# Softmax denominators by vector transposes and a spread read, padded low-rank blocks, and a two-level sum of exponentials

## What was changed

The sum over partitions is made on VectorE: `accm` is transposed in 32x32 blocks, reduced, the four partition quarters are copied side by side and reduced again, inverted and transposed to 32 x 32; a store to DRAM and a read broadcast to 128 partitions spread it. The six matmuls, the two bf16 splits and the two logarithm and exponential passes per head go. Neighbouring `pair` tiles are first added to each other in bf16, then to `acc`. The low-rank blocks of 64 rows are stored with 64 zero rows, and all multiply with 128 rows. FILL is spread evenly over the tiles, and the load of operand 6 stands behind the last head's spread.

```diff
-for _t in (5, 6, 18, *range(22, 60, 3)):
+for _t in (22, 30, 38, 46, 54, 60):
     FILL[_t] = 0
-for _t, _n in ((1, 2), (2, 3), (3, 4), (8, 3), (13, 3), (19, 6), (20, 2)):
+for _t, _n in ((1, 2), (2, 3), (3, 4)):
     FILL[_t] = _n
...
-        def spread_sums(j):
-            i = DEN[j]
-            t.wait_ge(s_lo, j + 1)
-            t.wait_ge(s_ex, i - 1)
-            for half in range(2):
-                a, b = half * 512, (half + 1) * 512
-                t.matmul(p_sc[i % 2][:, a:b], ones_sq[:, :], a_hi[:, a:b],
-                         start=True, stop=False)
-                t.matmul(p_sc[i % 2][:, a:b], ones_sq[:, :], a_mid[:, a:b],
-                         start=False, stop=False)
-                mm = t.matmul(p_sc[i % 2][:, a:b], ones_sq[:, :], ctxn[j % 2][:, a:b],
-                              start=False, stop=True)
-            mm.then_inc(s_sc, 1)
...
             if i == 0:
                 t.wait_ge(s_b2[p % 2], 16 * (p // 2 + 1))
-                return t.matmul(bank, b[0:64, 128:256], u_m[0:64, :], start=False, stop=True)
             if i == 3:
                 t.wait_ge(s_bd, p + 1)
-                return t.matmul(bank, b[:, 256:384], u_m[:, :], start=False, stop=True)
-            if i == 4:
-                return t.matmul(bank, b[0:64, 0:128], u_m[0:64, :], start=False, stop=True)
-            return t.matmul(bank, b[64:128, 0:128], u_m[64:128, :], start=False, stop=True)
+            n = (0, 3, 4, 6).index(i) * 128
+            return t.matmul(bank, b[:, n:n + 128], u_m[:, :], start=False, stop=True)
...
-        def reciprocal_sums(j):
-            i = DEN[j]
-            p = p_sc[i % 2][:, :]
-            s.activation(p, p, AF.Ln)._wait_ge(s_sc, i + 1).then_inc(s_ln, 1)
-            s.activation(recip[:, :], p, AF.Exp, scale=-1.0
-                         )._wait_ge(s_ln, j + 1).then_inc(s_ex, 1)
...
+        def join_pairs(j, g):
+            a, b = pair[(g - 1) % 3], pair[g % 3]
+            v.wait_ge(s_pr, 8 + 16 * j + g + 1)
+            if g == 1:
+                if j > 0:
+                    v.wait_ge(s_ac, 9 * j)
+                v.tensor_add(acc[:, :], a[:, :], b[:, :]).then_inc(s_ac, 1)
+            else:
+                v.tensor_add(b[:, :], a[:, :], b[:, :]).then_inc(s_jp, 1)
+
         def accumulate(j, g):
-            if g > 1:
-                v.wait_ge(s_ac, 16 * j + g - 1)
+            v.wait_ge(s_jp, 7 * j + g // 2)
             v.tensor_add(acc[:, :], acc[:, :], pair[g % 3][:, :]
...
+            v.transpose(recip[:, :], accm[:, :]).then_inc(s_st, 1)
...
+            v.tensor_reduce(sums[:, 0:32], recip.rearrange("p (b i) -> p b i", i=32),
+                            AX.X, ALU.add).then_inc(s_qd, 1)
...
+            for a in range(1, 4):
+                v.tensor_copy(sums[0:32, 32 * a:32 * a + 32],
+                              sums[32 * a:32 * a + 32, 0:32]).then_inc(s_qd, 1)
...
+            v.tensor_reduce(inv[0][:, :], sums[0:32, :].rearrange("p (a b) -> p b a", a=4),
+                            AX.X, ALU.add).then_inc(s_iv, 1)
...
+            v.reciprocal(inv[1][:, :], inv[0][:, :]).then_inc(s_iv, 1)
...
+            v.transpose(inv[2][:, :], inv[1][:, :]).then_inc(s_iv, 1)
...
                 if j == 31 and g == 15:
                     mask_ranks()
-                if g > 1:
+                if g % 2 == 1:
+                    join_pairs(j, g)
+                elif g > 2:
                     accumulate(j, g - 1)
+                if g == 0 and j > 0:
+                    transpose_sums(j - 1)
                 if g == 1 and j > 0:
-                    split_r1(j - 1)
+                    sum_blocks(j - 1)
+                    gather_quarters(j - 1)
                 if g == 2 and j > 0:
-                    split_lo(j - 1)
+                    sum_quarters(j - 1)
+                    invert_sums(j - 1)
+                    order_inverses(j - 1)
...
+        def spread_inverses(j):
+            sy.wait_ge(s_iv, 3 * j + 3)
+            sy.dma_start(out=inv_h.ap()[j].rearrange("(b k) -> b k", k=32),
+                         in_=inv[2][:, :]).then_inc(s_io, 16)
+            sy.wait_ge(s_io, 16 * j + 16)
+            sy.dma_start(out=recip[:, :], in_=inv_h.ap()[j:j + 1].partition_broadcast(128)
+                         ).then_inc(s_ii, 16)
+
...
         for q in (2, 3):
             o_in(0, q)
-        sy.wait_ge(s_ac, 16 * 32)
+        spread_inverses(31)
         operand(6, 0, 15)
...
-    bm = np.ascontiguousarray(np.tile(bm[:, :, [0, 1, 1]].reshape(16, 64, 384), (1, 2, 1))
-                              ).reshape(2048, 384)
+    br = f32(L0_ffn_B).T.reshape(64, 2, 16, 128).transpose(1, 2, 0, 3)
+    bm = np.zeros((16, 2, 64, 4, 128), np.float32)
+    bm[:, 0, :, 0] = bm[:, 0, :, 1] = bm[:, 1, :, 1] = br[1]
+    bm[:, 0, :, 2] = bm[:, 1, :, 3] = br[0]
+    bm = bm.reshape(2048, 512)
```

More of the change, by code:

```diff
@@ L15 @@
 AF = mybir.ActivationFunctionType
+AX = mybir.AxisListType
 ALU = mybir.AluOpType
@@ L24 @@
 ISQ = 1.0 / math.sqrt(128.0)
-T_DEN = 18
 RING = 12
@@ L107 @@
     CTX[_t] = [(0, _t - 2)]
[L110 to L116, removed]
+TILE = {(j, t): 64 * j + t for j in range(NJ) for t in range(64)}
 def build():
@@ L128, in build @@
     btb_h = nc.dram_tensor("btb", [128, 4], I32, kind="ExternalInput")
-    bm_h = nc.dram_tensor("bm", [NP * 128, 384], F32, kind="ExternalInput")
+    bm_h = nc.dram_tensor("bm", [NP * 128, 512], F32, kind="ExternalInput")
     gb_h = nc.dram_tensor("gbcol", [4, 1], F32, kind="ExternalInput")
@@ L139, in build @@
     part_h = nc.dram_tensor("part", [D, R], F32, kind="Internal")
+    inv_h = nc.dram_tensor("inverse", [NJ, R], F32, kind="Internal")
     spill_h = nc.dram_tensor("ctxspill", [128, 7 * 8192], BF16, kind="Internal")
@@ L157, in build @@
     s_sc, s_ex, s_cx, s_ev = sem("s_sc"), sem("s_ex"), sem("s_cx"), sem("s_ev")
-    s_pr, s_ac, s_ln, s_nm = sem("s_pr"), sem("s_ac"), sem("s_ln"), sem("s_nm")
+    s_pr, s_ac, s_nm = sem("s_pr"), sem("s_ac"), sem("s_nm")
     s_se, s_so, s_qs = sem("s_se"), sem("s_so"), sem("s_qs")
-    s_hi, s_r1, s_lo = sem("s_hi"), sem("s_r1"), sem("s_lo")
+    s_st, s_qd, s_iv, s_io, s_ii = sem("s_st"), sem("s_qd"), sem("s_iv"), sem("s_io"), sem("s_ii")
+    s_jp = sem("s_jp")
     s_gt, s_gv, s_um, s_cl = sem("s_gt"), sem("s_gv"), sem("s_um"), sem("s_cl")
@@ L177, in build @@
     idb = sb("idb_s", [128, 128], BF16)
-    ones_sq = sb("ones_sq", [128, 128], BF16)
+    sums = sb("sums", [128, 128], F32)
+    inv = [sb(f"inv{i}", [32, 32], F32) for i in range(3)]
     iota_s = sb("iota_s", [128, 1], F32)
@@ L195, in build @@
     bcol = sb("bcol", [128, 32], F32)
-    bt = [sb(f"bt{i}", [128, 384], BF16) for i in range(2)]
+    bt = [sb(f"bt{i}", [128, 512], BF16) for i in range(2)]
     xstk = ExitStack()
@@ L257, in build @@
     ostk.close()
-    a_hi = recip[:, 0:512].bitcast(BF16)
-    a_mid = recip[:, 512:1024].bitcast(BF16)
     gs = sinv[0:4, :]
@@ L270, in build @@
     p_tr = [p_sc[i // 2][:, (i % 2) * 512:(i % 2 + 1) * 512].bitcast(BF16) for i in range(4)]
-    last = DEN[NJ - 1] % 2
     p_f = [p_ctx[:, 0:512], p_ctx[:, 512:1024], p_q[0][:, :], p_q[1][:, :],
            p_sc[0][:, 0:512], p_sc[0][:, 512:1024], p_sc[1][:, 0:512], p_sc[1][:, 512:1024]]
-    p_o = [p_sc[1 - last][:, 0:512], p_sc[1 - last][:, 512:1024],
+    p_o = [p_sc[0][:, 0:512], p_sc[0][:, 512:1024],
            p_q[0][:, :], p_q[1][:, :], p_ctx[:, 0:512], p_ctx[:, 512:1024],
-           p_sc[last][:, 0:512], p_sc[last][:, 512:1024]]
+           p_sc[1][:, 0:512], p_sc[1][:, 512:1024]]
     KT_tile = KT[:, :].rearrange("p (c t i q) -> p c t q i", c=4, t=8, i=128)
@@ L360, in tensor_program @@
         t.wait_ge(s_idb, 16)
-        t.wait_ge(s_ms, 2)
         for r in range(5):
@@ L474, in tensor_program @@
                     f += 1
-                if tt == T_DEN and j > 0:
-                    spread_sums(j - 1)
                 if j == 31 and tt == 45:
@@ L517, in tensor_program @@
             if i == 0:
-                t.wait_ge(s_ex, DEN[31])
+                t.wait_ge(s_ex, TILE[31, 62] + 1)
                 t.wait_ge(s_um, 5)
@@ L522, in tensor_program @@
             elif i == 6:
-                t.wait_ge(s_ex, DEN[31] + 1)
+                t.wait_ge(s_ex, TILE[31, 63] + 1)
             if i in (0, 3):
@@ L526, in tensor_program @@
                 low_rank(0, i).then_inc(s_op, 1)
[L527 to L530, removed]
             else:
@@ L549, in scalar_program @@
     def scalar_program(s):
-        s.wait_ge(s_ms, 2)
+        s.wait_ge(s_ms, 1)
         for r in range(9):
@@ L619, in scalar_program @@
                     take_context(j - 1)
[L620 to L625, removed]
         take_context(31)
-        split_hi(31)
-        split_mid(31)
-        reciprocal_sums(31)
     def vector_program(v):
@@ L638, in vector_program @@
         v.memset(epsc[:, :], EPS).then_inc(s_ms, 1)
-        v.memset(ones_sq[:, :], 1.0).then_inc(s_ms, 1)
         for r in range(9):
@@ L827, in accumulate, with transpose_sums @@
```

(78 more changed lines are left out.)

## What the kernel has to compute

```python
x  = hidden                      # (2, 4096, 4096) float32
xn = (x - mean) / sqrt(var + 1e-5)
q  = rope(xn @ Wq)               # 32 heads of 128
K, V = kv_cache[block_table]     # 8 kv heads, 8192 keys of 128, each used by 4 heads
attn = softmax(q @ K.T / sqrt(128)); ctx = attn @ V
# rank-selected low-rank branch: lora_r = (xn @ A[:r].T) @ B[:, :r].T, r in (8, 16, 32, 64)
out = x + ctx @ Wo + (xn @ W.T + b) + lora_[top-1 of softmax(xn @ gate_w.T + gate_b)]
```

## Baseline

| | |
|---|---|
| median time | 3173.64 us |
| span of the profiled execution (slowest core) | 3171.3 us |
| TensorE matmul busy | 3094.6 us (98%) |
| VectorE busy | 2593.2 us (82%) |
| ScalarE busy | 2224.3 us (70%) |
| chain that ended last: TensorE's share | 92% |
| TensorE idle before the gate transposes of the last head (L440), until VectorE's `u_m` copy | 4.0 us |
| TensorE idle before the first output product (L492), until VectorE's mask product (L807) | 3.3 us |
| `accm` of the last head (L974) | starts at 2758.60 us, takes 1.24 us |
| output product starts | 2753.97 us |
| the three `xo` loads of 1,920 KB near there, issue to landing, median | 20.7 us |
| `ctxn` or `raw` store of 128 KB near there, issue to landing | 1.7 us |
| `bt` load, issue to landing | 4.0/4.7/6.7 us (min/median/max) |

### One profiled run, no edit

How to read it: one execution, slowest core, us unless ns; L and a number is a source line. 1 busy time by engine, 2 the same in 40 slices (tenths; PEclk the granted TensorE clock), 3 DMA queues, 4 the chain that set the end, 5 groups by cost and what they waited for, 6 DMA issues and landing times.

```text
span 3171.3 us, 37804 instructions; the slowest of 8 cores (3164.8 to 3171.3 us)
## 1 busy us (share of the span) xinstructions
PE 3094.6 (98%) x14179; PEld 1402.8 (44%) x14465; DVE 2593.2 (82%) x2173; ACT 2224.3 (70%) x2291; POOL 201.5 (6%) x245
## 2 busy tenths in 40 slices
PE   4999999999999999999999999999999999899999
PEld 3444444444444444444444444444444444344444
DVE  7755547999989999998999999899999998855555
ACT  6000007999999999999999999999999999600000
POOL 0000010001000100100010010001001000011110
PEclk9999999999999999999999999999999999999999
DMA  9888894014212500420241033023213302777775
GB/s 270 167 177 167 176 181 73 17 22 77 42 23 46 89 17 22 71 48 17 42 84 32 22 52 67 17 39 65 54 23 50 55 17 44 216 178 163 167 166 126
DMA packets 222206, 268.20 MB, mean 85 GB/s; under 512 B 140608, under 2 KB 156480, under 8 KB 215112
## 3 DMA queue, kind: packets, MB, share of 16 engines
q0 software_dynamic: 34704, 136.85, 26.2%
q1 hardware_dynamic: 187320, 128.90, 14.6%
HBM read 339.22 MB, written 47.58 MB: 122 GB/s over the span
## 4 chain that ended last, share of the span: by engine, by line
PE 92%; DVE 2%; ACT 2%; DMA 1%; issue 1%; SPq 1%; DVEq 0%
PE p_q L308 14%; PE p_sc L403 13%; PE p_ctx L418 13%; PE p_sc L406 13%; PE p_ctx L420 13%; PE p_sc L492 6%; PE p_sc L356 6%; PE p_ctx L492 3%; PE p_q L492 3%; PE p_q L356 3%; PE p_ctx L356 3%; ACT ex L616 1%; DVE acc L827 1%; DMA xr<-x 1%; ACT xnf L565 0%
## 5 line engine op out<-in xcount | busy, mean ns | idle before, releaser
L616 ACT ACTIVATE ex<-p_sc 128x1024 bf16<-128x1024 f32 x2048 | 2024.0, 1024 | 93.2 <-PE p_sc L406 52.7
L827 DVE TENSOR_TENSOR acc<-acc,pair 128x2048 f32<-128x2048 f32 x480 | 1096.9, 2285 | 3.3
L403 PE MATMUL p_sc<-qt,KT 128*128 128x512 bf16 x2015 | 765.2, 380 | 5.5 <-DMA KT<-ktr 2.8
L418 PE MATMUL p_ctx<-ex,V 128*128 128x512 bf16 x2020 | 766.9, 380 | 3.0 <-ACT ex L616 0.3
L406 PE MATMUL p_sc<-qt,KT 128*128 128x512 bf16 x1999 | 758.9, 380 | 2.2 <-issue 0.3
L420 PE MATMUL p_ctx<-ex,V 128*128 128x512 bf16 x1993 | 756.5, 380 | 1.5
L930 DVE TENSOR_TENSOR pair<-ex 128x2048 bf16<-128x2048 bf16 x480 | 585.8, 1220 | 169.4 <-ACT ex L616 167.8
L308 PE MATMUL p_q<-xnT,wq_t 128*128 128x512 bf16 x2070 | 717.9, 380 | 5.6 <-DVE t L766 3.1
L403 PEld LDWEIGHTS p_sc<-qt,KT 128*128 128x128 bf16 x2048 | 200.4, 98 | 277.3 <-ACT ex L616 33.4
L308 PEld LDWEIGHTS p_q<-xnT,wq_t 128*128 128x128 bf16 x2112 | 207.0, 98 | 253.3 <-issue 5.7
L418 PEld LDWEIGHTS p_ctx<-ex,V 128*128 128x128 bf16 x2048 | 200.6, 98 | 243.1 <-ACT ex L616 1.3
(11 more groups left out here) (169 smaller groups left out, 2091.1 us busy)
## 6 DMA issues: line engine op xcount, KB each, us to landing
wq_t<-wq POOLq DMA_DIRECT2D x33, 1024.0 KB, 9.3
fslot<-wf POOLq DMA_DIRECT2D x64, 512.0 KB, 8.5
oslot<-wo POOLq DMA_DIRECT2D x64, 512.0 KB, 12.8
xr<-x SPq DMA_DIRECT2D x16, 1024.0 KB, 13.0
cb<-xt SPq DMA_DIRECT2D x64, 256.0 KB, 7.8
part<-cb SPq DMA_DIRECT2D x64, 256.0 KB, 7.0
ob<-part SPq DMA_DIRECT2D x64, 256.0 KB, 9.9
out<-ob SPq DMA_DIRECT2D x64, 256.0 KB, 5.2
```

Of the source, the lines that this page charges most:

```text
L403: m0 = t.matmul(p_sc[i % 2][:, 0:512], kt, q[:, 0:512], start=True, stop=True)
L418: t.matmul(p_ctx[:, 0:512], v, ex[:, e:e + 512], start=(tc == 0), stop=(tc == 63))._wait_ge(s_ex, TILE[j, tc] + 1)
L616: s.activation(ex[:, e:e + R], p_sc[i % 2][:, :], AF.Exp, scale=ISQ)._wait_ge(s_sc, i + 1).then_inc(s_ex, 1)
L827: v.tensor_add(acc[:, :], acc[:, :], pair[g % 3][:, :])._wait_ge(s_pr, 8 + 16 * j + g + 1).then_inc(s_ac, 1)
```

## Expected

TensorE was taken to bound the heads. From 3173.6 us, 40 for the heads, 10 for padding and 4 for the last head came off, and 3 for the first output block were added: about 3122 us, range 3110 to 3137.

## Measured

Run time went down by 1.2%.

Over 22 runs of each, taken side by side, the changed kernel has a median of 3182.47 us (fastest 3126.30), the kernel before 3217.84 us (fastest 3172.52). The ratio, which leaves out runs more than 1.5% above the fastest of their kernel, is 0.9883, with an interval of 0.9841 to 0.9924: the change makes the kernel faster by about 37 us, or 1.2%, clear of the noise. In both kernels TensorE's clock drops for a while on pairs of cores. One drop makes a run some 28 us longer and two on the same pair 56 us, and that is what lifts the median of the change: of its 22 runs one ended without a drop (3126.30 us), seven at 3151 to 3159 us, seven at 3180 to 3186 us and seven later. Six of the 22 runs of the kernel before ended without one, at 3172.52 to 3173.74 us. So the fastest runs stand beside the ratio: 3126.30 against 3172.52 us, or 46 us.

A forecast was written before the change was run, and what follows sets the result against it.

The forecast's parts named there:

- Heads, 40 us from the slots: In 31 heads: six TensorE matmuls fewer save 1.30 us a head, 40 us, if the other engines keep up.
- the foretold way to a slower kernel: In every head: late read back stalls VectorE, 1.5 us or more a head lost, about 3180 us; slower 0.03.
- VectorE gains 8 us a head and the reductions take back what the splits took: In a head: bf16 adds for float adds gain VectorE about 8 us; transposes and reductions cost about the old splits.
- Padding, 10 us: Low-rank matmuls of 64 rows: 48 cost 0.21 us each of TensorE's pace, and padding gives back 10 us.
- Last head, 4 us: In the last head: TensorE idles 4.0 and 3.3 us on late VectorE; some 4 us of that should go.
- First output block, 3 us lost: After the last head: store, read back, then operand 6's load make the first output block end 3 us later.

The follow-up runs named there:

- a later comparison: The changed kernel once more, unedited, run beside the kernel before: ratio 0.9860 (0.9761 to 0.9958).
- the first four experiments: The changed kernel with six matmuls put back, low-rank blocks unpadded, float adds as before, or operand 6 loaded first; ratios 0.9974, 0.9892, 0.9893, 0.9889.

## Looking back

### Why the range missed, and how each term came out

Foretold was 3122 us (3110 to 3137), from a heads' gain of 40 us, 10 us for the padding, 4 us for the last head, and 3 us lost in the first output block. The step that failed is one the sum did not have: a drop of TensorE's clock was put at nothing, in the sum and in the range. With one drop the changed kernel takes about 3153 us and with two 3182 us, which is the median of its 22 runs, and both lie beyond the range. Inside the sum the first output block failed: it lost 10.3 us and not 3. Runs without a drop end at about 3126.4 us, 46 to 48 us below before and inside the range, but part of that is luck: the heads gave 6.7 us more than the 44 foretold for them and the last head, and the first output block took 7.3 us more than foretold, so the two errors nearly cancel. The ratio of 0.9883 stands for 3136.5 us (3123 to 3150), at the range's upper edge.

The main cause of the gain is TensorE's slots. Six matmuls for the sum over partitions went from each head of a stage in which TensorE was full. With six matmuls of the same size put back into each of 31 heads, and all else of the change left in, the stretch from the first to the last head took 40.0 us longer; 186 matmuls at 0.2155 us are 40.1.

- **Clock drops: put at nothing, and the step that failed.** The range was made from three runs of before within 0.7 us of each other, which had none. A drop on any pair of cores sets the whole time. These are the windows of core 6 of the profiled change, which had one (granted clock third from last):

```profile
500.00:550.00 50.00, 44.33 (x198) 19.50 (x196) 36.88 (x31) 40.46 (x42) 4.00 (x3) 0.93 0.42 63
550.00:700.00 150.00, 150.00 (x573) 62.18 (x572) 103.81 (x93) 118.50 (x118) 1.13 (x2) 0.81 0.12 26
700.00:750.00 50.00, 50.00 (x224) 22.10 (x223) 40.13 (x38) 45.31 (x46) 2.16 (x2) 0.96 0.08 20
```

These are those of core 2 of the same run, which had none:

```profile
550.00:700.00 150.00, 149.26 (x683) 67.84 (x695) 123.91 (x109) 142.40 (x145) 1.13 (x2) 1.00 0.12 28
700.00:750.00 50.00, 49.74 (x229) 22.57 (x232) 43.57 (x39) 47.16 (x49) 4.95 (x4) 1.00 0.36 61
```

The granted 0.81 lies between the two levels of 1.2 and 2.4 GHz. Core 6 took 572 and 223 loads where core 2 took 695 and 232; the 132 loads that it was short are 28 us at 0.2155 us each, and it ended at 3149.8 us, 28 us behind core 2. TensorE had idled for some 6 us before, for the first head's keys, but so it had on core 2, whose clock stayed. What sets off a drop is not shown, nor whether the change makes drops more frequent: 21 of its first 22 runs had one, and to go by their times 16 of 22 of before; in a later comparison two of five, and three of seven.

- **Heads, 40 us from the slots: right.** (The pace was foretold from 1500 us through 6933 loads, 0.2164 us and not 0.2163; the starts of the matmuls give 0.2155. It changes the term by 0.2 us.) ScalarE and VectorE kept up, as was said: TensorE's waits between the first and the last head add up to about 1 us on the core read. The store and read that spread the inverses land in a median of 1.3 and 3.7 us inside a head, and VectorE never waits for them there, so the foretold way to a slower kernel did not happen.
- **VectorE gains 8 us a head and the reductions take back what the splits took: about right.** The reductions take 3.9 us where the splits took 2.4. VectorE's work in a head fell by 6.3 us, and its share from 92% to 85%. What was not foreseen is what that room is for: with the float adds of before put back alone, the heads took 12 to 13 us more in the median, 9 of them ahead of the last head, and on one core TensorE waited five times, 15.7 us, for transposed keys.
- **Padding, 10 us: right.** With the blocks unpadded alone, the output blocks behind the first took 385.5 us instead of 376.0. Before a 64-row matmul 0.1 us is lost, and 0.1 us behind it.
- **Last head, 4 us: the mechanism was right, the term too small.** The two waits of TensorE for VectorE, 4.0 and 3.6 us, fell to 0.6 and 2.7 us. But the stretch of the heads gained 50.7 us, so 10.7 beyond the slots, not 4. With the six matmuls put back the parts can be read: 5.7 us are the last head (63.5 us for 69.2), of which the shorter wait is 3.4, and 5.2 us a slightly closer pace of TensorE in the 30 heads ahead of it (0.2158 us a load for 0.2164). VectorE's adds are not its source, since a core with the float adds put back keeps the closer pace; ScalarE's lost passes and the even filler are left, and no run parts them.
- **First output block, 3 us lost: mis-sized.** The store, the read back and the load of operand 6 behind them were put at 3 us. The block lost 10.3 us. The transfers around it had been priced by loads, 20.7 us to land, but the store of 4 KB was taken as short, like one of 128 KB that had landed in 1.7 us. That one was issued in a lull, with the 16 DMA engines 10% busy in those 4 us. Behind the operand and weight loads, with the DMA engines 84% busy, the 4 KB took 11.0 us, and the read and the load of operand 6 were issued only then. With the store and read of the last head left out, its context left unnormalised and the load issued at once, the block took 34.3 instead of 41.4 us, so the round trip is 7 of the 10 us; the other 3 go with waits for operands whose lateness is not explained. Issuing the load of operand 6 first took its wait from 9.8 to 2.2 us, but pushed the store to 14.6 us, and the output stage became 6 us longer.
- **First keys: missed, 2 to 3 us.** The wait for the first head's keys grew from 3.5 to 6.1 us (1.9 to 3.8 us on the eight cores of before). The even filler spends fewer projection matmuls before the tile that needs them; that this is the reason was not tried.

### What to carry to other kernels

Where TensorE is full, a sum over partitions made with a matrix of ones is paid in its slots, and the trace gives the price as count times pace; moved to an engine with room and spread by memory, it cost TensorE nothing while a whole stretch of other work lay between the read's issue and its use. The same round trip at the end of a stage stands behind the loads for the next one. So price a transfer by its neighbours at that moment and not by its size, and count twice where a second one waits for the first: a rest that occurs once may deserve the old way. A matmul on half the rows between full ones costs 0.2 us more than one padded with zeros. And a range made from three runs that agree holds only what those runs contained: here it lacked a clock drop, which most runs of both kernels had in the first comparison.

### What the runs showed of the hardware

- A store of 4 KB took 1.3 us to land inside the heads, 11.0 us behind the operand loads, and 14.6 and 17.9 us when a load of 1,920 KB had been issued just ahead. The Trainium skill says in "DMA: Bandwidth & Descriptors", section "Issuing engines are not separate DMA queues", that transfers run on the same 16 DMA engines and interleave whichever engine started them; the traces agree so far that the smallest transfer paid for its neighbours, and they don't show how the 16 engines shared it.
- VectorE adds over partitions and inverts the sums in 3.9 us for 128 x 1024 floats, by transposes in blocks of 32 x 32 and two reductions. The Trainium skill, "VectorE: DVE Perf Modes", section "Why `tensor_reduce` can't reduce along partition axis", says that VectorE can't move data between lanes and sends such sums to GpSimd; its block transpose (L788, 1.24 us) did move them here, so for this shape the measurement decides.
- A clock drop takes a pair of cores for some 160 us at a granted clock of 0.81 and most often costs 28 us: run times of the change came again and again at some 3126, 3153 and 3182 us. In one run the two pairs of a half of the chip ended some 20 and 40 us late.
- On the chip of the first four experiments the transfers ran longer in the feed-forward stage, and cores without a clock drop ended up to 18 us apart with the same kernel.
